# Blocks below the diagonal as stationary operands, W applied ahead of the aggregation, and 161 blocks multiplied in digits

**Profile.** One profiled execution on the slowest core, in us unless ns is written; L12 is line 12 of the kernel. 1 busy time (PEld: TensorE's weight loads), 2 busy tenths in 40 slices (PEclk: granted clock), 3 DMA queues, 4 the chain that ended last, 5 costly groups with the idle time before them and its releaser, 6 DMA issues.

```text
span 1050.7 us, 8741 instructions
## 1 busy us (share of the span) xinstructions
PE 874.4 (83%) x2712; PEld 500.0 (48%) x2712; DVE 876.2 (83%) x520; ACT 351.9 (33%) x698; POOL 166.4 (16%) x152
## 2 busy tenths in 40 slices
PE   0024257697999999999999999999969999989996
PEld 0002023243444444445454545454548777767784
DVE  5989988988889996897979797968349998899885
ACT  3021021120220202231313323111147677667773
POOL 2010021110211201121112111100120212251110
PEclk9976698799999999999999999999989999999998
DMA  9999999999999997998899988878558999999990
GB/s 358 422 422 420 422 421 420 418 383 395 422 419 423 420 421 262 346 361 342 320 375 313 359 315 334 312 298 279 217 200 327 356 355 355 346 333 365 368 367 11
DMA packets 53757, 367.71 MB, mean 350 GB/s; under 512 B 6208, under 2 KB 6336, under 8 KB 10448
## 3 DMA queue, kind: packets, MB, share of 16 engines
q1 hardware_dynamic: 51120, 358.70, 87.7%
q0 software_dynamic: 2592, 8.46, 2.3%
HBM read 362.94 MB, written 4.19 MB: 349 GB/s over the span
## 4 chain that ended last, share of the span: by engine, by line
PE 70%; DMA 14%; DVE 8%; POOL 2%; ACT 2%; issue 2%; SPq 1%; DVEq 0%; ACTq 0%; POOLq 0%
PE h_ps L493 45%; DMA block_sb<-adj 9%; PE h_ps L503 8%; PE h_ps L500 7%; PE h_ps L501 7%; DMA guest_sb<-adj 5%; DVE acc_sb L433 4%; DVE alo_sb L401 4%; POOL dinv_sb L657 2%; PE y_ps L520 1%; PE rows_ps L470 1%; ACT g_sb L615 1%; SPq L370 1%; ACT y_sb L577 0%; ACT ahi_sb L600 0%
## 5 line engine op out<-in xcount | busy, mean ns | idle before, releaser
L493 PE MATMUL h_ps<-block_sb,g_sb 128*128 128x512 f32 x1096 | 488.4, 605 | 44.6 <-DMA block_sb<-adj 33.8
L433 DVE TENSOR_TENSOR acc_sb<-acc_sb,block_sb 128x2048 f32<-128x2048 f32 x185 | 424.0, 2292 | 40.4 <-DMA block_sb<-adj 26.4
L493 PEld LDWEIGHTS h_ps<-block_sb,g_sb 128*128 128x128 f32 x1096 | 211.0, 194 | 312.2 <-issue 276.5
L401 DVE TENSOR_TENSOR alo_sb<-block_sb,ahi_sb 128x1024 fp32r<-128x1024 f32 x204 | 270.4, 1352 | 68.7 <-ACT ahi_sb L600 65.2
L600 ACT ACTIVATE ahi_sb<-block_sb 128x1024 fp32r<-128x1024 f32 x204 | 214.0, 1061 | 246.3 <-PE h_ps L503 162.8
L503 PE MATMUL h_ps<-alo_sb,ghi_late_sb 128*128 128x512 f32 x328 | 133.8, 408 | 14.7 <-DVE alo_sb L401 14.6
L500 PE MATMUL h_ps<-ahi_sb,ghi_late_sb 128*128 128x512 f32 x328 | 131.5, 401 | 8.7 <-DVE glo_late_sb L395 6.5
L501 PE MATMUL h_ps<-ahi_sb,glo_late_sb 128*128 128x512 f32 x328 | 129.9, 396 | 0.0
L657 POOL TENSOR_TENSOR dinv_sb<-rows_sb,power_sb 128x4 f32<-128x4 f32 x16 | 30.1, 1882 | 477.1 <-ACT rows_sb L611 477.1
L433 DVE TENSOR_TENSOR acc_sb<-acc_sb,guest_sb 128x2048 f32<-128x2048 f32 x39 | 89.4, 2292 | 12.5 <-DMA guest_sb<-adj 10.9
L470 PE MATMUL rows_ps<-ones_sb,fold_sb 128*128 128x1 f32 x128 | 17.2, 255 | 83.0 <-DVE fold_sb L443 83.0
(11 more groups left out here) (44 smaller groups left out, 468.2 us busy)
## 6 DMA issues: line engine op xcount, KB each, us to landing
block_sb<-adj SPq DMA_DIRECT2D x293, 1024.0 KB, 7.4
guest_sb<-adj SPq DMA_DIRECT2D x45, 1024.0 KB, 17.3
g_sb<-x SPq DMA_DIRECT2D x16, 256.0 KB, 9.0
xres_sb<-x POOLq DMA_DIRECT2D x16, 256.0 KB, 5.3
out<-y_sb POOLq DMA_DIRECT2D x16, 256.0 KB, 5.3
bias_sb<-b POOLq DMA_DIRECT2D x1, 64.0 KB, 7.2
wT_sb<-wT SPq DMA_DIRECT2D x1, 64.0 KB, 8.6
```

The lines of the kernel that those rows point to most:

```text
L401: nc.vector.tensor_tensor(alo_sb[:, k % SPLITS], slot_ap(slot_of[n])[:, half * HALF:(half + 1) * HALF], ahi_sb[:, k % SPLITS], ALU.subtrac ...
L433: nc.vector.tensor_tensor(acc_sb[:], before, flat, ALU.add).then_inc(sums_done, 1)
L493: mm = nc.tensor.matmul(bank[:], g_sb[:, j, a], slot_ap(slot_of[n])[:, a], start=start, stop=stop)
```

**Old kernel.**

| | before |
|---|---|
| median of 3 runs, us (lowest to highest) | 1052.26 (1049.98 to 1052.61) |
| span of the profiled execution, us | 1050.7 |
| PE busy, us (share) | 874.4 (83%) |
| VectorE busy, us (share) | 876.2 (83%) |
| ScalarE busy, us (share) | 351.9 (33%) |
| GpSimd busy, us (share) | 166.4 (16%) |
| loaded by the block queue | 358.70 MB |
| chain that ended last | PE 70%, DMA 14%, DVE 8% |

**Reference program.**

```python
# x: 8192 x 128, adj: 8192 x 8192, all float32
h = jnp.maximum(layernorm(x), 0.0)
A_hat = adj + eye(8192)
d = A_hat.sum(axis=1) ** -0.5
out = x + (d[:, None] * A_hat * d[None, :] @ h) @ W.T + b
```

**Patch.** Blocks are now of three kinds. 75 blocks below the diagonal ("stat") are multiplied with A's 128 x 128 tiles stationary and 129 moving columns: 128 of z and one of ones, whose product is the row sum, so VectorE does not add these blocks. z = d * (h W^T) replaces g: each strip of h is transposed and multiplied with W before it is used, and a finished output strip is only transposed back and scaled. 20 blocks keep the old whole product ("mov"). 161 blocks ("spl") are split into digits, in one piece of 2048 columns instead of two halves, the low digit written over the block itself; 45 of them lie below the diagonal and 35 on or above it in the first reading, 81 are the second loads. 181 blocks are still added by VectorE. Loads of a strip alternate between blocks above and below the diagonal. The instruction order of every engine is made by a list scheduler in `plan`, with the durations given in it. The diff, cut to its core:

```diff
--- before.py
+++ after.py
+WIDE = D + 1
 EPS = 1e-5
...
+BANKS = 5
+STAGES = 3
+SLOTS = 19
+BANDS = [4, 4, 4, 4, 4, 3, 3, 3, 2, 2, 2, 1, 1, 1, 1, 0]
+DIRECT_FROM = 11
+DIGITS_FROM = 5
+SPLIT_FROM = 6
+ALWAYS = 99
+STAGE_AT = 7
+SLOT_ENDS = [ALWAYS] * STAGE_AT + [6] * STAGES + [15, 13, 10, 11, 9, 8, 7, 5, 4]
+DIGITS_AT = {5: (17, 0), 6: (17, 1), 7: (16, 0), 8: (16, 1), 9: (14, 0), 10: (14, 1),
+             11: (13, 0), 12: (13, 1), 13: (11, 0), 14: (11, 1), 15: (10, 0)}
+PARTS_AT = {0: 18, 4: 15, 8: 12}
+GUESTS = [(12, 11), (8, 7), (4, 3)]
...
+def load_order(n):
+    loads = []
+    for s in range(n):
+        upper = list(range(reach(s, n) + 1, n)) + list(range(s, reach(s, n) + 1))
+        lower = list(range(s))
+        total = len(upper) + len(lower)
+        u = l = 0
+        for at in range(total):
+            if l < len(lower) and (u == len(upper) or l * len(upper) <= u * len(lower)):
+                loads.append((s, lower[l], False))
+                l += 1
+            else:
+                loads.append((s, upper[u], False))
+                u += 1
+    for i in list(range(DIRECT_FROM, n)) + list(range(DIRECT_FROM)):
+        for j in range(reach(i, n) + 1, n):
+            loads.append((i, j, True))
+    return loads
+def split_columns(s):
+    return range(DIGITS_FROM, s - 1) if s > SPLIT_FROM else range(0)
...
+    for k, (i, j, again) in enumerate(loads):
+        if not again and (j >= i or j in split_columns(i)):
+            summed.add(k)
+        if j < i:
+            kind_of[k] = "spl" if j in split_columns(i) else "stat"
+            window_of[k] = i
+        elif again or j <= reach(i, n):
+            kind_of[k] = "spl" if again or j >= SPLIT_FROM else "mov"
+            window_of[k] = n if again else j + 1
...
+    for k, (i, j, again) in enumerate(loads):
+        kind, w = kind_of.get(k), window_of[k]
+        if k in summed:
+            add("DVE", ("sum", k), 2.9 if i == j else 2.3, (i, 3), ("load", k))
+        if kind == "stat":
+            ready = [("st", i - 1)] if i > 1 else []
+            add("PE", ("stat", k), 3.6, (w, 3), ("load", k), ("zsc", j), *ready)
+        if kind == "mov":
+            add("PE", ("mov", k), 3.5, (w, 2), ("load", k), ("zsc", j), ("sum", k), *bank_needs[group_of[k]])
+        if kind == "spl":
+            before = [("sum", k)] if k in summed else []
+            add("ACT", ("hi", k), 1.95, (w, 4), ("load", k), ("zsc", j), *before, *bank_needs[group_of[k]])
+            add("DVE", ("lo", k), 2.3, (w, 1), ("hi", k))
+            add("PE", ("spl", k), 2.75, (w, 1), ("lo", k), ("zlo", j))
...
+    LOAD_US, LANDING_US = 2.52, 2.0
...
+            soonest = min(r[0] for r in ready)
+            first, rank, key = min((r for r in ready if r[0] <= soonest + 1e-9), key=lambda r: r[1])
+            if best is None or first < best[0]:
...
+            def block_low(n):
+                k = split_place[n] - 1
+                if n in sum_place:
+                    dve.wait_ge(sums_done, sum_place[n])
+                dve.wait_ge(high_ready, k + 1)
+                nc.vector.tensor_tensor(low_sb[slot_of[n]][:], slot_ap(slot_of[n]), high_sb[k % STAGES][:],
+                                        ALU.subtract).then_inc(low_ready, 1)
...
+            def turn_h(s):
+                pe.wait_ge(h_ready, (s + 1) * TILES)
+                if s >= 1:
+                    pe.wait_ge(z_ready, s)
+                for a in range(TILES):
+                    mm = nc.tensor.transpose(z_ps[:, a], x_sb[:, s % 2, a], ident_sb[:])
+                mm.then_inc(h_turned, 1)
+            def project(s):
+                pe.wait_ge(hT_ready, s + 1)
+                for a in range(TILES):
+                    mm = nc.tensor.matmul(z_ps[:, a], hT_sb[:, a * P:(a + 1) * P], wT_sb[:], start=True, stop=True)
+                mm.then_inc(projected, 1)
+            def stat(n):
+                s, j, _ = loads[n]
+                pe.wait_ge(block_loaded[slot_of[n]], 16 * fill[n])
+                pe.wait_ge(z_ready, j + 1)
+                first = stat_of[s][0] == ("stat", n)
+                if first:
+                    pe.wait_ge(rows_copied, s)
+                    if s >= 2:
+                        pe.wait_ge(stats_taken, s - 1)
+                tile = slot_ap(slot_of[n])
+                for a in range(TILES):
+                    for c in range(TILES):
+                        mm = nc.tensor.matmul(stat_tile(c), tile[:, a, c * P:(c + 1) * P], z_sb[:, j, a],
+                                              start=first and a == 0 and c % 2 == 0, stop=False,
+                                              skip_group_check=True)
+                mm.then_inc(stats_done, 1)
 
             def row_sums(s):
                 pe.wait_ge(folded, s + 1)
...
+                for c in range(TILES):
+                    mm = nc.tensor.matmul(stat_tile(c, 1, D), fold_sb[:, c * P:(c + 1) * P], ones_sb[:, 0:1],
+                                          start=s == 0 and c % 2 == 0, stop=True, skip_group_check=True)
+                mm.then_inc(rows_summed, 1)
...
+            def turn_stat(s):
+                first, last = open_bank(s, ("turn", s))
+                pe.wait_ge(stats_taken, s)
+                for c in range(TILES):
+                    mm = nc.tensor.matmul(h_ps[s % BANKS][:, c * P:(c + 1) * P], st_sb[:, c], ident_sb[:],
+                                          start=first and c == 0, stop=last, skip_group_check=True)
+                mm.then_inc(stats_turned, 1)
...
+            def split_mov(n):
+                j, g, k = loads[n][1], group_of[n], split_place[n] - 1
+                first, last = open_bank(g, ("spl", n))
+                high, low = high_sb[k % STAGES], low_sb[slot_of[n]]
+                pe.wait_ge(zlo_ready, zlo_place[j])
+                pe.wait_ge(high_ready, k + 1)
+                for a in range(TILES):
+                    nc.tensor.matmul(h_ps[g % BANKS][:], zhi_sb[j][:, a], high[:, a],
+                                     start=first and a == 0, stop=False, skip_group_check=True)
+                    nc.tensor.matmul(h_ps[g % BANKS][:], zlo_sb[j][:, a], high[:, a],
+                                     start=False, stop=False, skip_group_check=True)
+                pe.wait_ge(low_ready, k + 1)
+                for a in range(TILES):
+                    mm = nc.tensor.matmul(h_ps[g % BANKS][:], zhi_sb[j][:, a], low[:, a],
+                                          start=False, stop=last and a == TILES - 1, skip_group_check=True)
+                mm.then_inc(splits_done, 1)
...
+            def block_high(n):
+                i, j, _ = loads[n]
+                k = split_place[n] - 1
+                act.wait_ge(block_loaded[slot_of[n]], 16 * fill[n])
+                if i == j:
+                    act.wait_ge(diagonal_added, i + 1)
+                if k == 0:
+                    for q in range(STAGES):
+                        wait_slot_left(act, STAGE_AT + q)
+                if k >= STAGES:
+                    act.wait_ge(splits_done, k - STAGES + 1)
+                nc.scalar.activation(high_sb[k % STAGES][:], slot_ap(slot_of[n]), ACT.Copy).then_inc(high_ready, 1)
...
```

More of the change, by code:

```diff
@@ L39 @@
[L39 to L147, removed]
-        else:
[L149 to L165, removed]
-            at += 1
-    return loads, steps, slots, before, order, split, split_after
@@ new lines, with reach @@
+BANKS = 5
[12 more added lines that the diff above has]
+GUESTS = [(12, 11), (8, 7), (4, 3)]
+def reach(i, n):
+    return min(i + BANDS[i], n - 1)
@@ new lines, in plan, with add, finish, left @@
+def plan(n):
+    loads = load_order(n)
+    number = {load: k for k, load in enumerate(loads)}
+    second = {(i, j): k for k, (i, j, again) in enumerate(loads) if again}
+    work = {}
+    def add(engine, key, us, rank, *needs):
+        work[key] = (engine, us, rank, list(needs))
+    groups = list(range(n)) + list(range(DIRECT_FROM))
+    bank_needs = {g: [("evac", g - BANKS)] if g >= BANKS else [] for g in range(len(groups))}
+    members = {g: [] for g in range(len(groups))}
+    kind_of, summed, group_of, window_of = {}, set(), {}, {}
+    for k, (i, j, again) in enumerate(loads):
[7 more added lines that the diff above has]
+            window_of[k] = n if again else j + 1
+        else:
+            window_of[k] = i
+        if kind_of.get(k) in ("spl", "mov"):
+            group_of[k] = i if not again or i >= DIRECT_FROM else n + i
+            members[group_of[k]].append(k)
+    for s in range(n):
+        ln = [("tz", s - 2)] if s >= 2 else []
+        add("ACT", ("ln1", s), 2.0, (s - 1, 5), ("x", s), *ln)
+        add("ACT", ("ln2", s), 2.0, (s - 1, 5), ("ln1", s), ("mean", s))
+        add("ACT", ("ln3", s), 2.0, (s - 1, 5), ("scale", s))
+        add("POOL", ("mean", s), 0.9, (s - 1, 1), ("ln1", s))
+        add("POOL", ("scale", s), 4.0, (s - 1, 1), ("ln2", s))
+        add("PE", ("tz", s), 0.4, (s, 0), ("ln3", s), *([("zsc", s - 1)] if s else []))
```

(254 more changed lines are left out.)

467 lines of the change are left out of this document (209 added, 258 removed).

**Forecast.** No single engine was taken to bound the whole; PE, VectorE and loads each need 830 to 880 us. VectorE's 880 plus about 40 idle and 25 start and drain gave 945, plus 20 for chains 965 us, range 930 to 1010.

**Effect.**

| | before | after |
|---|---|---|
| median, us (lowest to highest) | 1052.43 (1049.98 to 1052.65) | 1109.35 (1104.6 to 1112.8) |
| span of the profiled execution, us | 1050.7 | 1106.2 |
| PE busy, us | 874.4 | 894.0 |
| VectorE busy, us | 876.2 | 802.0 |
| mean DMA rate over the span, GB/s | 350 | 332 |

The account below looks back on a forecast made before the run.

Parts of the forecast that it names:

- Levelling the engines: Whole kernel: the change pays by evening out load queue, PE and VectorE, hardly by removing work; all three need 830 to 880 us.
- a block with A's tiles stationary costs 3.6 us on PE and one split into digits 2.7: PE: 3.6 us per stationary block, no gain over 3.45 for a whole product; 2.7 us per split block.
- VectorE would need 880 us: VectorE: additions fall from about 240 to 165 (minus 180 us), splits rise from 102 to 161 (plus 160 us): about 880 us.
- additions, splits and products, once mixed, would run near the sum of the fullest engine: Whole kernel: the scheduler mixes this work instead of having it in stages; engines and loads each need 830 to 880 us.
- 25 for start and drain: Start and end of the kernel: about 25 us added to the engine time.
- 20 for chains: Row-scale chains and orders that don't fit the real durations: some 20 us more, from 945 to 965 us.
- The 40 us for VectorE in the early strips: Strips 1 to 6: VectorE cannot be full while the load queue bounds them, about 40 us lost.
- the 829 us of work: PE after the change: 75 x 3.6 + 20 x 3.45 + 161 x 2.7 + about 55 = 829 us, against 837 before.
- The strongest way to the other side: Every strip: fixed orders stall behind scaling chains, held blocks starve the queue; 8 us at 16 strips, 1060 to 1090; slower 0.06.

**Why the prediction was wrong.**

The main cause of the slowdown is that the load queue waits for slots, the places for one block in SBUF: it issues in order, and a load cannot start until the last reader of the block that its slot held before is done. The matrix is read in 16 strips of 16 blocks, then 81 blocks a second time. In strips 0 to 5 the scheduler refills a slot that was just left while up to 18 others stand empty; changing only that choice, with every order kept, took the kernel from 1109.35 to 1082.94 us. From strip 7 on a waiting load finds on average one free slot or fewer; keeping five more in use to the end, with the orders made anew and the z digits of one column read for all, took it to 1074.22 us. Both together gave 1034.41 us, 75 us less, and less than the 1050.69 us measured for the kernel before beside it. So the loss against the kernel before, 57 us, is more than paid by these two.

They do not bring the forecast, 965 us: 69 us are left. With both changes to the slots, the products that sum the rows of strip 5 start at 257.2 us and those of strip 15 at 769.8 (before, 257.3 and 753.4), and the second reading takes 262.9 us (before, 297.3). Levelling the engines paid in the second reading alone.

Point by point:

- That a block with A's tiles stationary costs 3.6 us on PE and one split into digits 2.7 was right: 3.58 us in the chain, 2.65 us in the second reading.
- That VectorE would need 880 us was wrong: it was busy 802.0 us. The terms given for it come to 876 - 180 + 160 = 856 us, and a low digit of 2048 columns took 2.34 us and not twice 1.35.
- That additions, splits and products, once mixed, would run near the sum of the fullest engine was the step that failed. The sum was 880 us of VectorE, 40 us for its idle time in strips 1 to 6, 25 for start and drain and 20 for chains, so 85 us without work. VectorE stood idle 304 of 1106 us: 109 in the first 300 us, 139 from 300 to 850 us and 56 after. Nothing was set down for the round trip of a slot: issue, landing, readers, next issue. In the window 300 to 850 us no engine was full (PE 0.91, VectorE 0.75, queue 0.80). Taking half of the stationary products away brought 1109.35 down to 1089.25 us; multiplying the 45 split blocks below the diagonal with A's tiles stationary instead, which gives PE about 41 us more work and leaves VectorE busy 604 us instead of 802, gave 1103.65 us.
- The 40 us for VectorE in the early strips were too few even where the queue is kept full: with both changes to the slots it moved 405 GB/s in the first 300 us, and VectorE was idle 91 us of them (41 in the kernel before).
- The sum also left out PE's idle time at the start. PE was busy 152 of the first 300 us (before, 164 of 300), because products need scales that come strip by strip; of the 829 us of work 677 were left at 300 us, so 977 us was the earliest end by the prediction's own figures. With only the choice of early slots changed it was 180 of 300.
- The scheduler's plan was part of the change, and it ends at 1027.6 us with the durations written in it (999.9 us with the five slots more), above the forecast's range of 930 to 1010 us. So 63 of the 144 us between forecast and result stand in the plan already, which has the waits and the slots that a sum by engines leaves out. Of the 79 us that the profiled execution (1106.2 us) took beyond the plan, 40 were there by strip 5 (its row sums planned at 253.1 us, measured at 293.3).
- The strongest way to the other side, that fixed orders stall at every strip behind the chain of row sum, power and scaling and that held blocks starve the queue, was right in its second half. It was priced at 8 us a strip and given a chance of 0.06, without counting slots, though the table of slot ends and the rule that picks a slot were part of the change. No run tested the first half by itself; GpSimd and ScalarE, which do the power and the scaling, make 3% of the chain that ended last.
- The levelling did come in the second reading: 263 us from the last row sums to the end, where the kernel before needed 297.

The Trainium skill (Perfetto Trace Analysis, Optimization Strategy) says that consistent bubbles on the engine that should be saturated can mean that there isn't enough SBUF for the next tile. The trace agrees from strip 7 on: one free slot or fewer when a load waited, and 35 us for five more. In strips 0 to 5 the same bubbles came with slots to spare. The Trainium skill (Perfetto Trace Analysis, Identifying the Most-Contended Engine) also says that matmul busy share is not a good measure of how close PE is to roofline, because pipelined instructions look smaller in the trace. No run here tests that reason. What the runs show is that a high busy share did not make PE the bound: at 0.91 (300 to 850 us) halving the stationary products gave only 20 us, and at 0.94 (423 of 450 us, with both changes to the slots) only 16.

What stays open: how much of the late shortage comes from the low digit lying in the block's own slot until PE has read it, and how much from the slots that stages, digits and parts retire; a run with the low digits elsewhere was not made. What bounds strips 8 to 15 at 51.6 us a strip with both changes to the slots (52.1 in the kernel before) was not settled; in that run too, a load that waited in strips 11 to 15 found no free slot. Nor was it settled whether the stationary form by itself pays, nor how much the new orders gave.

**What to carry to other kernels.**

When a schedule levels the engines, count the buffers as an engine of their own: how many are live in each stage, and how long one is away from issue to its last reader. A planner that breaks ties between free buffers should take the one that has been empty longest, since a tie in its clock is a wait on the chip as soon as a load or its readers end later than planned; here that choice alone was worth 26 us. Where a planner makes the orders, read the end of its plan before adding up engines: here it stood at 1027.6 us, and the sum at 965. Where no engine is full and taking work from the busiest moves little, look at what the load queue waits for.

**What the runs showed of the hardware.**

The granted clock moved with PE's work closely enough to hide savings. In the chain of the changed kernel a stationary block that came after a wait for a load took 5.48 us, one a little later 3.58 us (start us, us):

```profile
545.16 5.48 PE stat_ps L557 x32
...
558.83 3.58 PE stat_ps L557 x32
```

The windows have the clock of those moments in the third column from the end, and, in the first line, PE's busy time in the 10 us before, 6.86 us:

```profile
535.00:545.00 10.00, 6.86 (x45) 5.57 (x44) 9.79 (x5) 3.83 (x2) 0.00 (x0) 1.00 0.90 362
546.00:549.00 3.00, 3.00 (x16) 3.00 (x15) 3.00 (x2) 0.00 (x0) 0.00 (x0) 0.50 0.10 36
559.00:562.00 3.00, 3.00 (x29) 3.00 (x28) 0.69 (x1) 2.97 (x5) 0.00 (x0) 1.00 0.65 265
```

0.50 is 1.2 GHz and 1.00 is 2.4 GHz: the first block ran partly at the lower level. With half of the stationary products left out, the mean granted clock of the whole run fell from 0.919 to 0.879, and with both changes to the slots from 0.945 to 0.898. So in these runs part of the work taken from PE came back: at 1.8 us for each of 75 blocks 135 us were taken, and its busy time fell by 103 us without the changes to the slots and by 99.5 us with them.
